# Seven block products for the gate and up projections of a feed-forward layer

**Profile.** The page is one execution under the profiler, slowest core; times in us unless marked ns, Lnnn a source line. Parts: engine busy times, 40 slices in busy tenths (PEclk is TensorE's granted clock), DMA queues, the critical chain, the costliest instruction groups (busy, mean ns, idle before and its releaser), DMA issues.

```text
span 3662.8 us, 55060 instructions; the slowest of 8 cores (3627.3 to 3662.8 us)
## 1 busy us (share of the span) xinstructions
PE 3585.1 (98%) x20112; PEld 1918.7 (52%) x20112; DVE 1465.6 (40%) x1897; ACT 1251.3 (34%) x1582; POOL 289.6 (8%) x585
## 2 busy tenths in 40 slices
PE   6999999999999999999899999999999999999997
PEld 3544445554555555555444677754577764444443
DVE  3332007777777777777855211011111001111112
ACT  2332127777777777777622200000011000011000
POOL 1100001111111111111111000000000000000001
PEclk8999999999999999999999999999999999999998
DMA  7432515567565555455444543333354343375454
GB/s 200 140 128 95 110 31 82 91 93 104 88 98 86 88 110 92 93 88 86 151 185 164 164 138 116 133 140 124 107 186 157 121 150 121 114 225 184 161 180 143
DMA packets 178607, 464.04 MB, mean 127 GB/s; under 512 B 105568, under 2 KB 121952, under 8 KB 147296
## 3 DMA queue, kind: packets, MB, share of 16 engines
q1 hardware_dynamic: 150736, 340.86, 28.5%
q0 software_dynamic: 9168, 102.77, 17.8%
q10 hardware_dynamic: 18432, 16.79, 1.4%
HBM read 509.65 MB, written 131.07 MB: 175 GB/s over the span
## 4 chain that ended last, share of the span: by engine, by line
PE 95%; DVE 1%; DMA 1%; issue 1%; ACT 1%; POOL 0%; SPq 0%; DVEq 0%; ACTq 0%; POOLq 0%
PE ps L626 29%; PE ps L472 17%; PE ps L654 14%; PE ps L422 12%; PE ps L510 8%; PE ps L490 8%; PE ps L581 5%; DMA xs<-x 1%; DVE acc L744 1%; PE ps L387 1%; PE ps L560 0%; DMA dwr<-dwc 0%; ACT kh L982 0%; PE ps L518 0%; PE ps L519 0%
## 5 line engine op out<-in xcount | busy, mean ns | idle before, releaser
L626 PE MATMUL ps<-zT,gur 128*128 128x320 bf16 (+1 forms) x7040 | 1069.7, 315 | 0.0
L626 PEld LDWEIGHTS ps<-zT,gur 128*128 128x128 bf16 x7040 | 688.7, 98 | 380.0
L991 ACT ACTIVATE P<-ps 128x1024 bf16<-128x1024 f32 (+2 forms) x752 | 738.9, 985 | 351.6 <-PE ps L490 270.1
L744 DVE TENSOR_TENSOR acc<-acc,P 128x1024 f32<-128x1024 f32 (+4 forms) x752 | 744.3, 990 | 92.4 <-ACT P L991 14.0
L472 PE MATMUL ps<-xT_o,wr_o 128*128 128x512 bf16 (+1 forms) x3072 | 748.6, 370 | 2.3 <-ACT kh L982 0.4
L1069 ACT ACTIVATE sg<-ps,gs_sb 128x640 f32<-128x640 f32 (+1 forms) x132 | 100.2, 760 | 1312.9 <-PE ps L626 1312.8
L654 PE MATMUL ps<-dwr,h 128*128 128x512 bf16 x2464 | 532.5, 379 | 1.6 <-DMA dwr<-dwc 1.6
L880 DVE SCALAR_TENSOR_TENSOR h<-ps,us_sb,sg 128x640 bf16<-128x640 f32 (+1 forms) x132 | 110.7, 839 | 917.3 <-PE ps L626 911.2
L422 PE MATMUL ps<-wv,xT_o 128*128 128x512 bf16 x2048 | 452.7, 382 | 8.3 <-DMA wv<-wv 8.3
L472 PEld LDWEIGHTS ps<-xT_o,wr_o 128*128 128x128 bf16 x3072 | 297.5, 98 | 310.6 <-issue 9.8
L510 PE MATMUL ps<-P,vh 128*128 128x512 bf16 (+1 forms) x1760 | 433.4, 340 | 8.9 <-POOL P L1157 8.4
(11 more groups left out here) (66 smaller groups left out, 1288.4 us busy)
## 6 DMA issues: line engine op xcount, KB each, us to landing
gur<-guc SPq DMA_DIRECT2D x132, 1024.0 KB, 5.2
dwr<-dwc SPq DMA_DIRECT2D x132, 512.0 KB, 3.5
guc<-gu POOLq DMA_DIRECT2D x44, 1024.0 KB, 12.0
xs<-x SPq DMA_DIRECT2D x30, 1024.0 KB, 5.7
dwc<-dw POOLq DMA_DIRECT2D x22, 1024.0 KB, 10.4
vscr<-vst ACTq DMA_DIRECT2D x128, 128.0 KB, 1.9
vh<-vscr SPq DMA_DIRECT2D x16, 1024.0 KB, 9.4
x<-x SPq DMA_DIRECT2D x14, 1024.0 KB, 5.7
```

The costliest lines, as they stand in the source:

```text
L626: t = E.matmul(c.ps[:, bk + m * 512:bk + m * 512 + wd], gsl[:, half * 2048 + k * 128:half * 2048 + (k + 1) * 128], zT[:, k, m * wd:(m + 1) ...
L744: E.tensor_tensor(c.acc[:, dst:dst + w], c.acc[:, dst:dst + w], P[:, src:src + w], op=ALU.add).then_inc(S["zs"], 1)
L991: E.activation(c.P[g % 6][:, 0:nc], c.ps[:, b:b + nc], AF.Exp, scale=1.0 / 64.0).then_inc(S["edone"], 1)
```

**Timings so far.**

| what | value |
|---|---|
| time, median of 3 | 3664.43 us (3664.1 to 3664.97) |
| span of the profiled execution, core 5 (odd) | 3662.8 us |
| spans of the odd cores | 3660.7 to 3662.8 us |
| spans of the even cores | 3627.3 to 3630.4 us |
| PE, DVE, ACT busy | 3585.1, 1465.6, 1251.3 us |
| down product, 2464 matmuls | 532.5 us |
| granted clock of PE, stretches between 2040 and 3600 us | 1.00 |
| gate and up weights, 1024 KB a load, issue to landing | 5.2 us (median) |

**Reference program.**

```python
x = x + _layernorm(attention(_layernorm(x)))            # 4 x 4096 tokens of 2048
def _L0_ffn_ref(x, gate_w, up_w, down_w, gate_s, up_s, down_s):   # 5632 hidden
    g = jnp.einsum('th,ih->ti', xf, gate_w) * gate_s
    u = jnp.einsum('th,ih->ti', xf, up_w) * up_s
    hdn = jax.nn.silu(g) * u
    out = jnp.einsum('ti,hi->th', hdn, down_w) * down_s
x = x + _layernorm(_L0_ffn_ref(_layernorm(x), ...))
```

**Change tried.** The hidden tiles are taken in 22 pairs. The two tiles of a pair and the two halves of the 2048 inputs make a 2x2 block weight; the two input halves and the two token halves of a block make a 2x2 z. Their product is made by seven block products (in place of eight), for gate and for up. Four of the weight blocks and four of the z blocks are sums or differences (`w_combine`, `z_combine`, on DVE); products that several outputs share are added up in PSUM or by DVE. A product is 8 matmuls deep, on half of the block's tokens. The blocks are now 6 and 8 tiles on odd cores, 6, 6 and 6 on even ones. The weight sums are made in the first block, one pair ahead, and stored by GpSimd's queue to DRAM (4 x 512 KB for each pair); later blocks load all seven blocks of a pair (7 x 512 KB). z of blocks other than the first and the down output of all but the last block go to DRAM and come back; the layer norm then works on tiles loaded from there. The last block's down output, of 8 tiles on odd cores, stays in SBUF. The rest of the diff moves buffers and semaphores.

```diff
-NMV = 8
+NMV = 16
+NP = NI // 2
+ORD = (0, 5, 6, 4, 3, 1, 2)
...
-        self.ffn = [5, 5, 4] if odd else [5, 5, 4, 4]
+        self.ffn = [6, 8] if odd else [6, 6, 6]
...
+def z_form(c, K, b, r):
+    n = K.ffn[b] // 2
+    s = (0, 2, 3, 6, 4, 5, 1)[r]
+    return c.z[K.odd, b][:, s * n * 1024:(s + 1) * n * 1024].rearrange("p (t k c) -> p k t c", t=n, k=8)
...
+    def gate_up(b, n, r):
+        q = K.gbase[b] + 14 * n
+        w = K.ffn[b] * 64
+        role = {0: 0, 1: 0, 5: 2, 4: 2, 2: 2, 6: 4, 3: 4}[r]
+        if b == 0:
+            wt = g_first(c, n, r)
+            if r < 2:
+                E.wait_ge(S[f"ra{n % 2}"], 16 * (n // 2 + 1))
+            elif r == 3:
+                E.wait_ge(S[f"rb{n % 2}"], 16 * (n // 2 + 1))
+            else:
+                E.wait_ge(S["sc"], 4 * n + {4: 1, 5: 2, 6: 3, 2: 4}[r])
+        else:
+            m = 7 * n + ORD.index(r)
+            k = m % len(K.gslots[b])
+            wt = c.gw[odd, b][k][:]
+            E.wait_ge(S[f"gl{k}"], 16 * K.loads_of(b, m))
+        zf = z_form(c, K, b, r)
+        a = 6 * (K.gbase[b] // 14 + n)
+        for gu in range(2):
+            if r == 0:
+                if q == 0:
+                    E.wait_ge(S["ofree"], 2 * K.no - 2)
+                elif n == 0:
+                    E.wait_ge(S["dfree"], dbase - 8 + gu + 1)
+                elif q > 0 and gu == 0:
+                    E.wait_ge(S["ga"], a - 1)
+                elif q > 0:
+                    E.wait_ge(S["gd"], q - 3)
+            if r == 5:
+                if q == 0:
+                    E.wait_ge(S["t3f"], K.no - 2)
+                elif n == 0:
+                    E.wait_ge(S["dfree"], dbase - 8 + gu + 3)
+                elif q > 0:
+                    E.wait_ge(S["gd"], q - 2 + gu)
+            if r == 6:
+                if q == 0:
+                    E.wait_ge(S["ofree"], 2 * K.no - 1)
+                elif n == 0:
+                    E.wait_ge(S["dfree"], dbase - 8 + gu + 5)
+            if r in (4, 3, 2):
+                E.wait_ge(S["gd"], q + {4: 1, 3: 3, 2: 5}[r] + gu)
+            if r == 1:
+                E.wait_ge(S["ga"], a + 1 + gu)
+            bk = K.fbank(b, role + gu)
+            for k in range(8):
+                t = E.matmul(c.ps[:, bk:bk + w].rearrange("p (t c) -> p t c", c=128),
+                             wt[:, gu * 1024 + k * 128:gu * 1024 + (k + 1) * 128],
+                             zf[:, k], start=k == 0 and r in (0, 5, 6), stop=k == 7,
+                             skip_group_check=r not in (0, 5, 6))
+            t.then_inc(S["gq"], 1)
...
-                    k = og * tb + t
-                    bk = ((d0 + k) % 8) * 512
+                    n = og * tb + t
+                    bk = K.fbank(b, 6 + n)
...
+                    x = E.matmul(c.ps[:, bk:bk + 512],
+                                 h[i % 2 + 2 * (2 * t // tb)][:, 2 * ch + i // 2, (t % (tb // 2)) * 128:(t % (tb // 2) + 1) * 128],
...
+    def z_combine(b, k):
+        B11, B12, B21, B22, T1, T2, T4 = (z_part(c, K, b, x) for x in range(7))
+        if k == 0:
+            E.tensor_tensor(T1, B12, B11, op=ALU.subtract).then_inc(S["zf"], 1)
+        elif k == 1:
+            E.wait_ge(S["zf"], 4 * b + 1)
+            E.tensor_tensor(B12, B22, B12, op=ALU.subtract).then_inc(S["zf"], 1)
+        elif k == 2:
+            E.wait_ge(S["zf"], 4 * b + 1)
+            E.tensor_tensor(T2, B22, T1, op=ALU.subtract).then_inc(S["zf"], 1)
+        else:
+            E.wait_ge(S["zf"], 4 * b + 3)
+            E.tensor_tensor(T4, B21, T2, op=ALU.subtract).then_inc(S["zf"], 1)
+    def w_combine(n, k):
+        A11, A12, S4, A22, S1, S2, A21 = (g_first(c, n, r) for r in range(7))
+        if k == 0:
+            E.wait_ge(S[f"rb{n % 2}"], 16 * (n // 2 + 1))
+            E.tensor_tensor(S1, A21, A22, op=ALU.add).then_inc(S["sc"], 1)
+        elif k == 1:
+            E.wait_ge(S[f"ra{n % 2}"], 16 * (n // 2 + 1))
+            E.wait_ge(S["sc"], 4 * n + 1)
+            E.tensor_tensor(S2, S1, A11, op=ALU.subtract).then_inc(S["sc"], 1)
+        elif k == 2:
+            E.tensor_tensor(A21, A11, A21, op=ALU.subtract).then_inc(S["sc"], 1)
+        else:
+            E.wait_ge(S["sc"], 4 * n + 2)
+            E.tensor_tensor(S4, A12, S2, op=ALU.subtract).then_inc(S["sc"], 1)
...
+        if 6 <= u < 8:
+            w_combine(0, u - 6)
+        elif 8 <= u < 12:
+            if u == 8:
+                E.wait_ge(S["t3f"], 6)
+            z_combine(0, u - 8)
+        elif 12 <= u < 14:
+            w_combine(0, u - 10)
...
+        E.wait_ge(S["gq"], g + 3)
+        E.wait_ge(S["ga"], a + 1)
+        E.tensor_tensor(vg, Y, sg, op=ALU.add).then_inc(S["gd"], 1)
+        E.wait_ge(S["gq"], g + 4)
+        E.wait_ge(S["ga"], a + 2)
+        E.tensor_tensor(vu, Yu, su, op=ALU.add).then_inc(S["gd"], 1)
+        if b > 0 and n == 0:
+            E.wait_ge(S["fw0"], 32 * b)
+            E.wait_ge(S["fw1"], 32 * b)
+        E.wait_ge(S["gq"], g + 5)
+        E.tensor_tensor(wg, Z, sg, op=ALU.add).then_inc(S["gd"], 1)
+        E.wait_ge(S["gq"], g + 6)
+        E.tensor_tensor(wu, Zu, su, op=ALU.add).then_inc(S["gd"], 1)
+        if b == 0 and n == 0:
+            E.wait_ge(S["zrd"], K.no - 1)
+            E.wait_ge(S[f"ys{(K.no - 2) % 3}"], 16 * ((K.no - 2) // 3 + 1))
+        if b == 0 and n + 1 < NP:
+            w_combine(n + 1, 0)
+        if ln:
+            ln_add(0)
+        E.wait_ge(S["gq"], g + 7)
+        E.wait_ge(S["gd"], g + 3)
+        E.tensor_tensor(wg, Y, wg, op=ALU.add).then_inc(S["gd"], 1)
+        E.wait_ge(S["gq"], g + 8)
+        E.wait_ge(S["gd"], g + 4)
+        E.tensor_tensor(wu, Yu, wu, op=ALU.add).then_inc(S["gd"], 1)
+        if b == 0 and n + 1 < NP:
+            w_combine(n + 1, 1)
+        E.wait_ge(S["gq"], g + 9)
+        E.tensor_tensor(vg, Z, vg, op=ALU.add).then_inc(S["gd"], 1)
+        E.wait_ge(S["gq"], g + 10)
+        E.tensor_tensor(vu, Zu, vu, op=ALU.add).then_inc(S["gd"], 1)
+        if b == 0 and n + 1 < NP:
+            w_combine(n + 1, 2)
+        if ln:
+            ln_add(1)
+        if b == 0 and n < 2:
+            zevac(K.no - 2 + n, 2048)
+        if odd and b > 0 and n == 14:
+            E.wait_ge(S["so"], 16 * K.foff[b])
+        E.wait_ge(S["ga"], a + 3)
+        E.wait_ge(S["gd"], g + 6)
+        E.scalar_tensor_tensor(h22, wu, dgate, wg, ALU.mult, ALU.mult).then_inc(S["gd"], 1)
+        E.wait_ge(S["ga"], a + 4)
+        E.wait_ge(S["gd"], g + 8)
+        E.scalar_tensor_tensor(h21, vu, dgate, vg, ALU.mult, ALU.mult).then_inc(S["gd"], 1)
+        E.wait_ge(S["gq"], g + 12)
+        E.wait_ge(S["ga"], a + 5)
+        E.scalar_tensor_tensor(h11, Xu, ugate, s11, ALU.mult, ALU.mult).then_inc(S["gd"], 1)
+        E.wait_ge(S["gq"], g + 13)
+        E.tensor_tensor(sg, Y, sg, op=ALU.add).then_inc(S["gd"], 1)
+        E.wait_ge(S["gq"], g + 14)
+        E.tensor_tensor(su, Yu, su, op=ALU.add).then_inc(S["gd"], 1)
+        if b == 0 and n == 0:
+            E.wait_ge(S["zrd"], K.no)
+            E.wait_ge(S[f"ys{(K.no - 1) % 3}"], 16 * ((K.no - 1) // 3 + 1))
+        if b == 0 and n + 1 < NP:
+            w_combine(n + 1, 3)
+        E.wait_ge(S["ga"], a + 6)
+        E.wait_ge(S["gd"], g + 13)
+        E.scalar_tensor_tensor(h12, su, ugate, sg, ALU.mult, ALU.mult).then_inc(S["gd"], 1)
...
+                if b < last and og == 1 and t < 4:
+                    if t == 0:
+                        E.wait_ge(S["zl"], 16 * sum(K.ffn[1:b + 2]))
+                    z_combine(b + 1, t)
...
+        E.wait_ge(S["gq"], g + 1)
+        E.activation(sg, X, AF.Identity).then_inc(S["ga"], 1)
+        E.wait_ge(S["gq"], g + 2)
+        E.activation(su, Xu, AF.Identity).then_inc(S["ga"], 1)
+        if ln:
+            ln_norm(0)
+        E.wait_ge(S["gd"], g + 5)
+        E.activation(wg, wg, AF.Silu, scale=dgate).then_inc(S["ga"], 1)
+        E.wait_ge(S["gd"], g + 7)
+        E.activation(vg, vg, AF.Silu, scale=dgate).then_inc(S["ga"], 1)
+        if ln:
+            ln_norm(1)
+        if b > 0 and n == 0:
+            E.wait_ge(S["fw0"], 32 * b)
+            E.wait_ge(S["fw1"], 32 * b)
+        E.wait_ge(S["gq"], g + 11)
+        E.activation(s11, X, AF.Silu, scale=ugate).then_inc(S["ga"], 1)
+        E.wait_ge(S["gd"], g + 12)
+        E.activation(sg, sg, AF.Silu, scale=ugate).then_inc(S["ga"], 1)
...
+    for n in range(NP):
+        for k, r in enumerate((4, 5, 6, 2)):
+            E.wait_ge(S["sc"], 4 * n + k + 1)
+            E.dma_start(d["sgu"].ap()[n, k], g_first(c, n, r)).then_inc(S[f"ss{n % 2}"], 16)
...
+                if n + 2 < NP:
+                    E.wait_ge(S["gq"], 14 * n + 10)
+                    E.wait_ge(S[f"ss{n % 2}"], 64 * (n // 2 + 1))
+                    row2_load(n + 2)
+                    E.wait_ge(S["gq"], 14 * n + 12)
+                    row1_load(n + 2)
+            else:
+                g = K.gbase[b]
+                step = K.ln_step
+                if n % step == 0 and n > 0 and n // step <= K.ffn[b - 1] and step == 2:
```

(237 more changed lines are left out.)

300 lines of the change are left out of this document (176 added, 124 removed), and 4 rows, old and new, of the table SEMS.

**Forecast.** The prediction took PE to bound the feed-forward part. From 3664 us it took 136 for gate and up, added 10 for the end and 13 for PE's waits: 3551 us, between 3534 and 3585 us 8 times in 10.

**After the run.** The edit saved 2.5% of the run time.

| what | before | after |
|---|---|---|
| time, median | 3664.41 us (3664.1 to 3664.97) | 3571.49 us (3566.88 to 3576.53), 4 runs |
| ratio | | 0.9746, 95% interval 0.9732 to 0.9759 |
| span of the profiled execution | 3662.8 us (core 5) | 3575.0 us (core 1) |
| spans of the odd cores | 3660.7 to 3662.8 us | 3563.2 to 3575.0 us |
| spans of the even cores | 3627.3 to 3630.4 us | 3450.9 to 3455.8 us |

The kernel is 93 us faster, 2.5%. The forecast was 3551 us, and its range of 3534 to 3585 us holds the result, 20 us above its likeliest value. In some executions behind the experiments, of the kernel before too, one die had a lower granted clock (0.84 to 0.98 over the kernel), so the medians given there (3663.4 us for the kernel before) leave these out, and the ratios, which keep two of the kernel before at 0.98, have wide intervals.

The account below looks back on a forecast made before the run.

Parts of the forecast that it names:

- PE bounds this part: Feed-forward part: PE bounds the kernel, its groups showing almost no idle time.
- a matmul of 384 columns takes 163 ns: Gate and up: 384 columns come to 163 ns, between 136 ns at 320 and 216 ns at 512.
- the term of -136 us: Gate and up, odd cores: 2464 matmuls per block, 933 us together in place of 1069.7, take 136 us off PE's path.
- the even cores gain about 168 us: Even cores: they should gain about 168 us and stay shorter than the odd ones.
- no stall comes inside a pair of the first block: Inside a pair: 18.2 us on PE, against 8 us for DVE's 14 operations and at most 9 us of weight sums.
- The weight sums: Inside a pair, beside DVE's 14 operations: four weight sums take at most 9 us.
- the strongest risk: First block, 230 GB/s: 22 pairs stretched from 18.2 to 26 us return 172 us, about 3723 us; slower by over 0.2%: 0.05.
- starting the first pair behind DVE's last output tile and the sums of z: First pair's start, and sums of z between block 0's down tiles: some 10 to 15 us of PE, 13 in the sum.
- the end costs 10 us more: After PE's end, 8 tiles instead of 4: 9 us of adds, a little statistics, less what hides: plus 10 us.
- -123: PE's path: -136 us for gate and up, with +13 us for the first pair's start and the sums of z.

**Why the prediction was right, and where it was 20 us off.**

The main cause of the measured outcome is that seven block products replace eight on an engine that is the bottleneck. A pair of hidden tiles takes 112 matmuls, back to back, where eight products would take 128. In the trace gate and up took 1069.7 us before and 932.5 us after. With one product of each pair made twice, and all else left as changed, gate and up took 1065.5 us and the kernel 3693.9 us in place of 3571.5: 122 us more, and 30 us more than before the change. So 133 of the 137 us are the product left out, and 4 us come with the larger blocks. The rest of the change (blocks, buffers, sums, the DRAM round trips of z and of the down output) costs more than it brings, about 30 us together, which the product left out more than pays.

- That PE bounds this part, and that a matmul of 384 columns takes 163 ns: right. It was 162.5 ns; the term of -136 us measured -137 us.
- That the even cores gain about 168 us and don't set the time: right. They went from about 3628 to about 3454 us, 174 us.
- That no stall comes inside a pair of the first block: right from its third pair on. A pair lasts 18.20 us in a row; DVE was busy 66% and the DMA engines 65%, at 244 GB/s. The weight sums were forecast at most 9 us a pair; they took 1.22 us each, 4.9 us: a sum of 2048 bf16 columns took about half of the 2.29 us of the f32 residual add of 2048 columns. Those for the first pair ran beside the last tiles of the Wo stage.
- That the strongest risk was the first block's traffic, which at 230 GB/s might stretch a pair from 18.2 to 26 us: the pair did not stretch.
- That starting the first pair behind DVE's last output tile and the sums of z cost PE 10 to 15 us together: too small, the waits and what hangs on them cost about 18 us. PE's waits grew by 14 to 16 us on each odd core. 9.4 us are one wait in the first pair, for DVE and ACT, which are still at the last tile of the stage before. Twice 1.83 us are for h, in front of which DVE takes a transposed tile out of PSUM as soon as PE has made it (read from the timeline, not tested). 2.9 us are down tiles behind the sums of z. The forecast put nothing for the clock: the first wait took PE to half clock for the next 16 matmuls, 1.6 to 2.3 us, and a stop of 2.6 us at the sums of z did so again, with 1.6 us more in the down product. With ACT's two copies and DVE's first adds moved ahead of the last tile's statistics the first wait fell to 1.3 us, PE ended 7.3 to 9.8 us earlier on three odd cores and 2.7 us on the fourth, and the kernel took 3563.2 us.
- That the end costs 10 us more: this is the step that failed most. From PE's end to the core's end it was 24.2 us before and 42 us after, 50 us on core 1, which was the last in two of the four runs: plus 18 to 26. The forecast counted DVE's adds and put nothing for the transfers. DVE's part was right: its last add ended 25.5 us after PE in place of 15.9, plus 9.6 us. What was missed is behind it: from the last add to the end it took 16.5 us in place of 8.3. Eight adds in a row took 17.70 us, so 1 MB every 2.21 us asks for 474 GB/s, more than the 418 to 425 GB/s that the full DMA engines moved, and six of the eight residual tiles are loaded only after PE has ended, since their buffers lie where h lies, which PE reads until then. Without those six loads the last add came no sooner, but the end took 36 us and the kernel 3559.5 us: the loads cost 6 us, the stores that queue behind DVE 2 us. The Trainium skill, DMA: Bandwidth & Descriptors, section "Where 436 GB/s comes from", puts the ceiling of the 16 ports at 435 GB/s; this trace agrees, with 425 GB/s at a DMA share of 1.02. The same section of the Trainium skill holds a core to about 358 GB/s between HBM and SBUF; here the measurement decides against it, with 425 GB/s after the even cores had ended (3456 us).

The sum on PE's path, each odd core against itself and in the mean: -137 for gate and up, +15 for the waits, +2 for the half clock of the first pair, +2 for the down product and +3 for a start 0.5 to 3.3 us later add up to -115 us, and PE's end moved by just that in the mean (-113 to -117 us). From the mean end of PE to the median time it is 48.9 us (3571.5 - 3522.6), where it was 26.8 us before: +22, and together -93. So the forecast missed by about 8 us on PE's path, where it had -123, and by 12 us in the end. Both errors have the same sign and add up to the 20 us.

Open: why core 1's end took 8 us more in two of four runs. In the profiled one a residual load landed only 24.4 us after its issue (15.2 us at most on core 3), so that DVE's last add came 4.5 us late, and in its last 11 us the core moved at most 48 GB/s. What held up its transfers no run here tells; the kernels of the experiments didn't show it, two of which keep the loads.

**What to carry to other kernels.**

Where the matrix engine is the bottleneck and DVE is idle for most of a stage, a block scheme with fewer products pays by its count of matmuls, if sums and partial outputs are ordered so that no product waits in the steady pair. Price the ends as well: a larger last block has more tiles to normalise, load and store after the last matmul. Work out both the vector engine's pace and the bytes at the full rate of the DMA engines, loads and stores together; here 14.7 MB at about 420 GB/s are 35 us, which reach past DVE's last add at 25.5 us. At the seam of two stages look at which work of the old stage stands ahead of the first work of the new one in each engine's order.

**What was not expected of the hardware.**

- Eight stores of 1 MB issued about 2.2 us apart fill the DMA engines by themselves: share 1.01 at 416 GB/s, and 6.2 us from issue to landing; with six loads beside them 12.7 us.
- A stop of 9.4 us took PE's granted clock from 1.00 to 0.50 on core 1, and the next 16 matmuls took 5.04 us; on core 3 after the same stop they took 4.51 us, the clock having come back sooner. Shorter stops did it too: behind waits of 2.1 to 3.5 us the same 16 matmuls took 4.1 to 4.4 us at 0.50 on three cores, and on a fourth, after 2.1 us, 2.76 us at 1.00.
- A GpSimd operation on 128x1 took 0.22 us alone and 2.12 us beside DVE's f32 add of 2048 columns, at the end of the kernel before.
- One core of eight moved at most 48 GB/s from 3564 us to its end at 3575 us, when the three others with the same program had ended or were within 2 us of it.
